# Attention and ternary layer on eight cores: the first stage's loads put into another order and other pieces

**Profiler page.** One profiled execution on the slowest core, in us unless ns is written; L12 is line 12 of the kernel. 1 busy time (PEld: TensorE's weight loads), 2 busy tenths in 40 slices (PEclk: granted clock), 3 DMA queues, 4 the chain that ended last, 5 costly groups with the idle time before them and its releaser, 6 DMA issues.

```text
span 1242.2 us, 18460 instructions; the slowest of 8 cores (1211.2 to 1242.2 us)
## 1 busy us (share of the span) xinstructions
PE 1105.3 (89%) x5416; PEld 513.5 (41%) x5416; DVE 755.3 (61%) x1685; ACT 525.5 (42%) x982; POOL 153.3 (12%) x285
## 2 busy tenths in 40 slices
PE   0699998999998989999989999988976589999996
PEld 0355543444444444444444444433432234444442
DVE  1576546787678678788778779759765702112111
ACT  0444423566366466566566566546644500000000
POOL 2000000101101111111111111110111002211111
PEclk9999998888889999999999999989988789999998
DMA  9945112957857986866986886994797397974551
GB/s 178 247 151 176 42 26 72 184 104 148 155 119 159 137 166 140 163 161 135 162 187 126 167 189 137 151 174 107 146 175 111 73 341 168 234 252 136 164 159 68
DMA packets 228258, 189.10 MB, mean 152 GB/s; under 512 B 184504, under 2 KB 184632, under 8 KB 226112
## 3 DMA queue, kind: packets, MB, share of 16 engines
q1 hardware_dynamic: 202144, 108.18, 41.7%
q0 software_dynamic: 26016, 79.74, 26.9%
HBM read 122.83 MB, written 41.98 MB: 133 GB/s over the span
## 4 chain that ended last, share of the span: by engine, by line
PE 71%; DMA 11%; DVE 7%; issue 6%; SPq 3%; ACT 2%; DVEq 0%; ACTq 0%; POOLq 0%; POOL 0%
PE ps_t L617 15%; PE ps_j L617 13%; PE ps_s L740 9%; PE ps_t L717 5%; PE ps_j L740 4%; PE ps_t L740 4%; PE ps_s L699 4%; PE ps_s L700 4%; PE ps_s L617 4%; DMA pt<-es 3%; DMA y_dram<-xy 3%; PE ps_s L603 3%; PE ps_j L717 2%; DMA xt<-X 2%; SPq L436 2%
## 5 line engine op out<-in xcount | busy, mean ns | idle before, releaser
L1057 ACT ACTIVATE es<-ps_s,nmx 128x128 bf16<-128x128 f32 (+15 forms) x128 | 149.1, 1165 | 218.9 <-DVE nmx L941 184.1
L941 DVE TENSOR_REDUCE nmx<-ps_s 128x1 f32<-128x128 f32 (+15 forms) x128 | 164.9, 1289 | 76.0 <-PE ps_s L702 75.9
L1045 ACT ACTIVATE eg<-kpb,nmg,qp 128x128 bf16<-128x128 bf16 (+14 forms) x120 | 148.7, 1239 | 75.4 <-DVE es L957 75.3
L699 PE MATMUL ps_s<-kT,qT 128*128 128x512 bf16 (+2 forms) x320 | 119.7, 374 | 50.5 <-ACT es L1057 48.6
L617 PE MATMUL ps_t<-xnT,qf 128*128 128x512 bf16 x512 | 123.0, 396 | 6.3 <-DMA qf<-tern 6.3
L617 PE MATMUL ps_j<-xnT,qf 128*128 128x512 bf16 x512 | 121.8, 393 | 0.1
L617 PE MATMUL ps_j<-xnT,wq 128*128 128x512 bf16 x480 | 117.3, 401 | 0.0
L700 PE MATMUL ps_s<-kT,qT 128*128 128x512 bf16 (+2 forms) x320 | 116.8, 377 | 0.0
L617 PE MATMUL ps_t<-xnT,wq 128*128 128x512 bf16 x480 | 114.6, 394 | 0.0
L957 DVE TENSOR_TENSOR es<-es,eg 128x128 bf16<-128x128 bf16 (+15 forms) x128 | 92.8, 725 | 13.7 <-DVE es L955 0.5
L968 DVE TENSOR_TENSOR yb<-ps_s,yb 128x512 f32<-128x512 f32 x32 | 20.2, 685 | 121.4 <-PE ps_s L740 116.5
(11 more groups left out here) (161 smaller groups left out, 1612.7 us busy)
## 6 DMA issues: line engine op xcount, KB each, us to landing
xt<-X SPq DMA_DIRECT2D x16, 1024.0 KB, 7.1
wf<-WF POOLq DMA_DIRECT2D x32, 512.0 KB, 6.8
xy<-XT SPq DMA_DIRECT2D x64, 256.0 KB, 4.7
y_dram<-xy POOLq DMA_DIRECT2D x64, 256.0 KB, 4.6
yb<-y_dram SPq DMA_DIRECT2D x64, 256.0 KB, 6.3
OUTT<-yb POOLq DMA_DIRECT2D x64, 256.0 KB, 3.8
wq<-WQ POOLq DMA_DIRECT2D x32, 256.0 KB, 9.4
ao_dram<-ao POOLq DMA_DIRECT2D x64, 128.0 KB, 3.3
```

The lines of the kernel that those rows point to most:

```text
L699: pe.matmul(o, q0, kT[:, k0:k0 + w], start=True, stop=False)
L941: ve.reduce_max(nmx[s % 2][:], ps_s[:, b0:b0 + (s % NT + 1) * 128], AX.X, negate=True).then_inc(v_mx, 1)
L1045: ac.activation(e[:, 0:kl - 128], kpb[h % 2][:, 0:kl - 128], AF.Exp, bias=nmg[:, s:s + 1], scale=qp[:, s:s + 1], accum_out=sm[:, 2:3])
L1057: ac.activation(es[s % 3][:, 0:kl], ps_s[:, b0:b0 + kl], AF.Exp, bias=nmx[s % 2][:], accum_out=sm[:, 0:1]).then_inc(a_es, 1)
```

**Starting point.**

| what | us |
|---|---|
| time before, median of 3 (1221.65 to 1337.32) | 1229.24 |
| span of the profiled execution, slowest of 8 cores (1211.2 to 1242.2) | 1242.2 |
| TensorE busy in it | 1105.3 (89%) |
| VectorE busy | 755.3 (61%) |
| ScalarE busy | 525.5 (42%) |
| first small work of VectorE (head scales) | 20.78 |
| first transposes of TensorE | 33.82 |

**Reference program.**

```python
xn = _layernorm(x, axis=-1)
# attention branch
q = (x @ Wq).reshape(Bn, Tn, H, DH).transpose(0, 2, 1, 3)
k = (x @ Wk).reshape(Bn, Tn, KVH, DH).transpose(0, 2, 1, 3)
v = (x @ Wv).reshape(Bn, Tn, KVH, DH).transpose(0, 2, 1, 3)
q = _apply_rope(q, cos, sin)
k = _apply_rope(k, cos, sin)
...
out = jax.nn.softmax(scores, axis=-1) @ v          # causal
geo = qp[..., :, None] * kp[..., None, :]          # first 3 channels of q, k on a direction per head
geo_out = jax.nn.softmax(geo, axis=-1) @ v
out = out + scales * jax.lax.stop_gradient(geo_out - out)
...
return out @ Wo
# ternary branch: weights quantised to -1, 0, 1 by row
q_weight = ternary_quantize(weight)
return jnp.einsum('bsi,oi->bso', x, q_weight) + bias
# layer
x = x + _L0_attn_ref(xn, ...) + _L0_ffn_ref(xn, ...)
```

**Patch.** The X tile 0 is loaded first, in two halves with a semaphore each; the identity follows, then tile 1; tile 2 waits for the second piece of WV; the other five tables come after tile 8. GpSimd waits for the first half of tile 0 before it starts WV, and WV has one semaphore per piece, which the V job of tile 0 waits for piece by piece. WK is laid out on the host by the quarter of the key columns that one K job uses, and quarter q is loaded when 3 + q tiles are normalised. WQ and WF wait for later tiles. The work on the head scales moves behind the tile loop, and ScalarE does one square root on a constant ahead of its loop.

```diff
@@ -238,7 +238,7 @@
     inp("X", [T, C], F32)
     inp("XT", [C, T], F32)
     inp("WQ", [H, 128, NCH * 256], F32)
-    inp("WK", [128, NCH * 512], F32)
+    inp("WK", [4, 128, NCH * 128], F32)
     inp("WV", [128, NCH * 512], F32)
     inp("WO", [4, 128, NCH * 512], F32)
     inp("WF", [C, C], F32)
@@ -312,6 +312,7 @@
         bst = [new(f"bst{k}", 24, F32) for k in range(2)]
         st = [new(f"st{k}", 8, F32) for k in range(2)]
         thr = new("thr", 2, F32)
+        warm = new("warm", 2, F32)
         qp = new("qp", H * NT, F32)
         nmg = new("nmg", H * NT, F32)
         tqa = new("tqa", 4, F32)
@@ -353,10 +354,12 @@
             return ps_t[n % 2][:, :].bitcast(BF16)
 
 
+        d_id = sem("d_id")
         d_const = sem("d_const")
+        d_xh = sem("d_xh")
         d_xt = [sem(f"d_xt{k}") for k in range(3)]
-        d_wv = sem("d_wv")
-        d_wk = sem("d_wk")
+        d_wv = [sem(f"d_wv{k}") for k in range(4)]
+        d_wk = [sem(f"d_wk{k}") for k in range(4)]
         d_wq = sem("d_wq")
         d_wf = sem("d_wf")
         d_cs = [sem(f"d_cs{k}") for k in range(4)]
@@ -409,15 +412,19 @@
 
         @block.sync
         def _(sp):
-            for dst, src in ((ident, "ident"), (dirs, "dirs"), (maskS, "maskS"), (maskG, "maskG"),
-                             (hs, "HS"), (bias, "BIAS")):
-                sp.dma_start(out=dst[:], in_=ap[src][:]).then_inc(d_const, 16)
-
-            for tt in range(NT):
+            sp.dma_start(out=xt[0][:, 0:1024], in_=ap["X"][0:128, 0:1024]).then_inc(d_xh, 16)
+            sp.dma_start(out=xt[0][:, 1024:2048], in_=ap["X"][0:128, 1024:2048]).then_inc(d_xt[0], 16)
+            sp.dma_start(out=ident[:], in_=ap["ident"][:]).then_inc(d_id, 16)
+            for tt in range(1, NT):
+                if tt == 2:
+                    sp.wait_ge(d_wv[1], 16)
                 if tt >= 3:
                     sp.wait_ge(a_norm, tt - 2)
                 sp.dma_start(out=xt[tt % 3][:], in_=ap["X"][tt * 128:(tt + 1) * 128, :]
                              ).then_inc(d_xt[tt % 3], 16)
+                if tt == 8:
+                    for dst, src in ((dirs, "dirs"), (maskS, "maskS"), (maskG, "maskG"), (hs, "HS"), (bias, "BIAS")):
+                        sp.dma_start(out=dst[:], in_=ap[src][:]).then_inc(d_const, 16)
                 if tt % 4 == 3:
                     sp.dma_start(out=cs[tt // 4][:], in_=ap["CS"][tt // 4]).then_inc(d_cs[tt // 4], 16)
 
@@ -498,12 +505,13 @@
 
         @block.gpsimd
         def _(gp):
+            gp.wait_ge(d_xh, 16)
             for q in range(4):
                 gp.dma_start(out=wv[:, q * 2048:(q + 1) * 2048],
-                             in_=ap["WV"][:, q * 2048:(q + 1) * 2048]).then_inc(d_wv, 16)
+                             in_=ap["WV"][:, q * 2048:(q + 1) * 2048]).then_inc(d_wv[q], 16)
             for q in range(4):
-                gp.dma_start(out=wk[:, q * 2048:(q + 1) * 2048],
-                             in_=ap["WK"][:, q * 2048:(q + 1) * 2048]).then_inc(d_wk, 16)
+                gp.wait_ge(a_norm, 3 + q)
+                gp.dma_start(out=wk[:, q * 2048:(q + 1) * 2048], in_=ap["WK"][q]).then_inc(d_wk[q], 16)
 
             def load_wq(h, q):
                 gp.dma_start(out=wq[:, q * 1024:(q + 1) * 1024],
@@ -526,9 +534,10 @@
                              in_=xy[k % 3][:]).then_inc(d_y[k % 3], 16)
 
             for q in range(4):
+                gp.wait_ge(a_norm, 8 + q)
                 load_wq(0, q)
             for q in range(2):
-                gp.wait_ge(a_norm, 9 + q)
+                gp.wait_ge(a_norm, 12 + q)
                 load_wf(0, q)
             copied(gp, JOB[("KP", 3)])
             gp.dma_start(out=kp_dram, in_=kprow[0:H, :]).then_inc(d_kp, 16)
@@ -596,9 +605,10 @@
                 n = JOB[("V", tt)]
                 turned(pe, TURN[("x", tt, 0)])
                 turned(pe, TURN[("x", tt, 1)])
-                pe.wait_ge(d_wv, 16 * 4)
                 o = open_job(n)
                 for c in range(NCH):
+                    if tt == 0 and c % 4 == 0:
+                        pe.wait_ge(d_wv[c // 4], 16)
                     lo = (tt // 4) * NCH * 512 + c * 512 + (tt % 4) * 128
                     m = pe.matmul(o, xnT[:, lo:lo + 128], wv[:, c * 512:(c + 1) * 512],
                                   start=c == 0, stop=c == NCH - 1)
@@ -619,8 +629,8 @@
                     m.then_inc(p_job, 1)
 
             def k_job(tb, mth):
-                by_block(("K", tb, mth), lambda c: wk[:, c * 512 + mth * 128:c * 512 + mth * 128 + 128],
-                         0, NCH, lambda: pe.wait_ge(d_wk, 16 * 4))
+                by_block(("K", tb, mth), lambda c: wk[:, mth * 2048 + c * 128:mth * 2048 + c * 128 + 128],
+                         0, NCH, lambda: pe.wait_ge(d_wk[mth], 16))
 
             def q_part(key, c0, c1):
                 _, h, tb, half = key
@@ -642,7 +652,7 @@
                     m = pe.matmul(o[:, j:j + 1], qT[:, lo:lo + 128], dirs[:, h:h + 1], start=True, stop=True)
                 m.then_inc(p_job, 1)
 
-            pe.wait_ge(d_const, 16 * 6)
+            pe.wait_ge(d_id, 16)
             for tt in range(NT + 1):
                 if tt < NT:
                     pe.wait_ge(a_norm, tt + 1)
@@ -660,6 +670,8 @@
 
             for tb in range(4):
                 pe.wait_ge(v_rp, 4 * ROPE[("k", tb, 1)] + 4)
+                if tb == 0:
+                    pe.wait_ge(d_const, 16 * 5)
                 o = open_job(JOB[("KP", tb)])
                 for kv in range(KVH):
                     k0 = kcol(kv, 0, tb * 512)
@@ -770,10 +782,7 @@
 
         @block.vector
         def _(ve):
-            ve.wait_ge(d_const, 16 * 6)
-            hs2v = hs2[:].rearrange("p (a b) -> p a b", b=2)
-            ve.tensor_scalar(hs2v[:, :, 0], hs[:], -1.0, 1.0, ALU.mult, ALU.add).then_inc(v_hs, 1)
-            ve.tensor_copy(hs2v[:, :, 1], hs[:]).then_inc(v_hs, 1)
+            ve.memset(warm[:, 0:1], 1.0).then_inc(v_hs, 1)
 
             def turn_x(tt):
                 n = TURN[("x", tt, 1)]
@@ -837,10 +846,15 @@
                 if tt < NT:
                     x, b, t = xt[tt % 3], bst[tt % 2], st[tt % 2]
                     v0 = 5 * tt
-                    ve.wait_ge(d_xt[tt % 3], 16 * (tt // 3 + 1))
+                    if tt == 0:
+                        ve.wait_ge(d_xh, 16)
+                    else:
+                        ve.wait_ge(d_xt[tt % 3], 16 * (tt // 3 + 1))
                     if tt >= 2:
                         ve.wait_ge(a_norm, tt - 1)
                     for q in range(4):
+                        if tt == 0 and q == 2:
+                            ve.wait_ge(d_xt[0], 16)
                         i = ve.bn_stats(b[:, 6 * q:6 * q + 6], x[:, q * 512:(q + 1) * 512])
                     i.then_inc(v_st, 1)
                     ve.wait_ge(v_st, v0 + 1)
@@ -861,6 +875,10 @@
                     rope(("k", (tt - 7) // 4, (tt - 7) % 4 // 2))
                 if 14 <= tt < 18:
                     ternary(0, tt - 14)
+            ve.wait_ge(d_const, 16 * 5)
+            hs2v = hs2[:].rearrange("p (a b) -> p a b", b=2)
+            ve.tensor_scalar(hs2v[:, :, 0], hs[:], -1.0, 1.0, ALU.mult, ALU.add).then_inc(v_hs, 1)
+            ve.tensor_copy(hs2v[:, :, 1], hs[:]).then_inc(v_hs, 1)
             for kv in range(2):
                 rope(("k", 3, kv))
 
@@ -995,6 +1013,8 @@
                     ac.wait_ge(d_qf, 16 * o)
                 ac.activation(tern[:], wf[:], AF.Abs, accum_out=thr[:, 0:1]).then_inc(a_abs, 1)
 
+            ac.wait_ge(v_hs, 1)
+            ac.activation(warm[:, 1:2], warm[:, 0:1], AF.Sqrt)
             for tt in range(NT + 2):
                 if tt < NT:
                     t = st[tt % 2]
@@ -1082,7 +1102,7 @@
         return np.ascontiguousarray(w.reshape(-1, 128, NCH * n))
 
     base = {
-        "WQ": by_partition(wq, 256), "WK": by_partition(wk, 512)[0], "WV": by_partition(wv, 512)[0],
+        "WQ": by_partition(wq, 256), "WK": by_partition(wk, 128), "WV": by_partition(wv, 512)[0],
         "WO": by_partition(wo, 512), "WF": wf, "BIAS": bias, "HS": hs_rep,
         "CS": _CONSTS["CS"], "ident": _CONSTS["ident"],
         "dirs": _CONSTS["dirs"], "maskS": _CONSTS["maskS"], "maskG": _CONSTS["maskG"],
```

**Outcome.** The kernel now needs 0.59% less time.

The changed kernel takes 1222.2 us, median of 19 executions, where the kernel before takes 1229.49 in as many; the ratio is 0.9941, with a 95% interval of 0.9915 to 0.9966. That is 7 us less (4 to 10), where 21, less a little, were forecast.

The account below looks back on a forecast made before the run. Loads bound only the start, TensorE the rest: first turn 13 us, four steps to 38, about 2 more, so fifth turn at 40 instead of 61. About 1227 less 21, less a little, gave 1207; predicted 1208 us, range 1198 to 1222.

Parts of the forecast that it names:

- a gain of some 21 us in the first stage: Start of the kernel: fifth turn (tile 4 transposed by TensorE) at 40 us instead of 61, passed on to the end.
- Tile 0 alone: First X tile, 1.05 MB, loaded without competition: landed near 8 us, first turn near 13 us.
- The rates: Transfers at the start: hardware queue about 318 GB/s, casting queue about 163 GB/s of all engines; WV takes 13 us.
- its last piece, forecast at some 24 us: Last piece of WV, which V of tile 0 waits for, at some 24 us.
- The rival that the prediction feared: WK quarters take over 12.0 us, TensorE stalls at four tiles, the 21 us are eaten: 1236 us; no separate chance given.
- a total of transfers until the fifth turn: Five X tiles 16.5 us, WV 13, first WK quarter 3: about 33 us, some 35 with the start.
- a chain of four equal steps: First to fifth turn: four steps of 6.33 us from 13 give 38 us.
- The term of 2 us: Added before the fifth turn for tile 2's wait on half of WV and V of tile 0's on its last piece.
- The base: Time of the kernel before, the middle of the lower two measured times, taken as about 1227 us.

**Why the prediction was wrong.**

**The main cause.** The forecast was a gain of some 21 us in the first stage, handed on whole to the end, and the first stage gave 9.6: the first scores matmul came at 190.80 instead of 200.43 (medians of the eight cores). The whole kernel gained 7 us, 4 to 10 by its interval, which holds the 9.6. Most of the missing part went in one step. On core 6 TensorE turned tile 2 15.47 us after tile 1; in the kernel before that step took 6.29. WV's load, which the kernel before had behind it when tile 0 came (its last piece landed at 20.5 us, tile 0 at 26.2), now stands between tile 1 and tile 2 and takes 13.1 us of all transfer engines. With three of WV's four pieces left out (and tile 2's load waiting for the one that is left) the first scores came at 182.38 and the kernel took 0.9846 of the time before (0.9803 to 0.9888), instead of 0.9941.

**Step by step, core 6.** The turn of tile 0 came 20.56 us sooner. The step to tile 1 was the same. The step to tile 2 gave back 9.18 us. The steps to tiles 3 and 4 took 6.31 and 8.17 us, where they had taken 8.17 and 6.23: together nothing. The step to tile 5 took 9.36 instead of 7.83 and gave back 1.5 more. 20.56 less 9.18, less 1.53, less 0.13 of small differences, is the 9.72 us by which this core's first scores came sooner (190.51 instead of 200.23), and from the sixth turn on no step differs.

**What was right.** Tile 0 alone was to be complete near 8 us and turned near 13: it was, at 8.18 (start of the last statistics) and 13.26. The rates were right: WV in 13 us of all engines was forecast, 13.1 measured; its last piece, forecast at some 24 us, was taken up at 26.88. What is saved at the start does arrive at the end: TensorE is busy without a gap from the first K job (55.49 us) to 188.36, and with three quarters of WV left out the first scores came 18.1 us and the end 19 us (14 to 24) before those of the kernel before. The rival that the prediction feared, a quarter of WK that takes over 12 us, did not come: on core 6 the quarters took 9.8 to 11.7 us, and TensorE waited for none of them, nor for WQ or WF.

**The step that failed.** The prediction set a total of transfers until the fifth turn beside a chain of four equal steps, took the longer, the chain, and added 2 us for tile 2's wait on half of WV and for V of tile 0. That holds only if each tile is there when its step begins. Counted up to tile 2 alone the same rates say otherwise: three X tiles, 3.15 MB at 318 GB/s, are 9.9 us, and WV is 13, so by this estimate the last of them is in some 23 us after the start, whichever it is. The turn of tile 2 stands behind all of them, since TensorE does V of tile 0, which needs the whole of WV, before it. Here tile 2 was the last: its statistics began at 27.80, and its turn came 7.3 us later, at 35.11, where the forecast's terms (13, two steps of 6.33, and 2) put it near 27.7. The term of 2 us measured 9.2.

Two smaller errors lie on top. One of the four steps takes 8.2 us and not 6.3, in both kernels. After the change it is the one to tile 4, and the chain that ended last shows why: VectorE takes the statistics of tile 4, whose load was in at 34.6 us, only after its copy of V of tile 1, and TensorE does that V after the turn of tile 2 (start us, us, what):

```profile
36.97 4.62 PE ps_s L613 x16
...
41.69 0.06 DVE vt L828
...
42.30 2.47 DVE bst L858 x4
```

And TensorE did the fifth turn and the V job behind it at a lower clock. In windows of core 6 after the change (us, busy by engine with TensorE first, granted clock, DMA share, GB/s):

```profile
45.00:49.00 4.00, 0.93 (x5) 0.20 (x3) 3.79 (x10) 2.75 (x3) 0.00 (x0) 1.00 1.02 258
49.00:51.00 2.00, 1.41 (x14) 1.44 (x15) 0.79 (x3) 0.65 (x2) 0.53 (x1) 0.61 0.73 127
51.00:53.00 2.00, 2.00 (x10) 0.94 (x8) 0.92 (x3) 0.32 (x1) 0.00 (x0) 0.54 0.81 233
53.00:55.00 2.00, 2.00 (x11) 0.88 (x10) 0.00 (x0) 2.00 (x2) 0.00 (x0) 1.00 1.06 269
```

After 3.66 us of waiting the granted clock was 0.61 and 0.54, near its 1.2 GHz level. The 16 transposes took 1.86 us there; in the kernel before the same turn took 1.05.

Of the 11.3 us that are missing on this core (21 less 9.7), the term of 2 us has 7.2, the long step 1.8, the lower clock 1.5, and roundings the rest. The base was off as well: the middle of the lower two times (1221.65 and 1229.24) is 1225.4 and not "about 1227", and the median of all 19 is 1229.49. Of the 14.2 us between the forecast of 1208 and the measured 1222.2, which lies 0.2 us above the stated range, 2.5 lie between 1227 and 1229.49, and 11.7 in the gain.

**Not the wait that was added.** The load of tile 2 waits for WV's second piece, and this wait stands in the chain that ended last. With it alone taken out, tile 2 was there 7.4 us sooner, but WV's last piece came at 36.68 us instead of 26.88, and the first scores at 191.78, no sooner than the 190.80 with the wait. With the hold on WV taken out instead, tile 1 was late and the first scores came at 190.81. Three orders of the same bytes end together, within 1 us. The queues share the engines, and neither is stopped: with the wait out the X queue's share of the first 30 us rose from 49.1 to 56.5%, and the casting queue's fell from 43.7 to 36.6%. The Trainium skill says in "DMA: Bandwidth & Descriptors", section "Queues, rings and completion order", that each DMA engine goes round robin between the queues that have work for it, packet by packet. These shares agree with that: a load that is asked for early takes its turns from whatever is under way.

**The fixed order of TensorE has its part.** V of tile 0 needs all of WV and stands before the turn of tile 2, which needs none. With the three first V jobs put behind the turn of tile 3 (and VectorE's copies of them behind the statistics of tile 4), and the wait out, the same bytes gave first scores at 186.16, 4.6 us sooner than the change did and 5.6 us sooner than with the wait out alone. About half of the 9.2 us can thus be had back with no byte saved, by the order of the two engines' jobs; what each of them gives by itself was not tried.

**Which part of the change earned the gain.** Neither half earns it alone: with WK, WQ and WF early again, the rest as changed, the first scores came at 197.18, 3.3 us of gain. With these late alone, in the kernel before, they came at 197.91, 2.5 us of gain. Both together give 9.6, and 3.3 and 2.5 add up to 5.8 only. In the kernel before WK and WQ did little harm, since from tile 0 on the pace was that of the engines (27.1 us for four steps, 26.7 with them held back); once tile 0 is early, they are in the way of tiles 2 and 4, whose statistics on core 6 began at 31.05 and 48.22 us with these loads early and at 27.80 and 42.30 without.

**What to carry to other kernels.**

When loads are put in order of use, lay the bytes out along the order of the consumer, step by step, and take at each step the later of "its bytes are in" and "the step before is done"; a total of bytes beside a total of steps hides a tile that waits in the middle. Moving one load ahead of another that the same job needs gained nothing here: X before WV and WV before X ended within 1 us of each other, while WK, WQ and WF, which aren't needed yet, moved back were worth 6.4 us. And where an in-order engine does a job with late bytes before one with early bytes, try that order before tuning the waits of the queues: here it gave 4.6 us, and the waits gave none.

**What the runs showed of the hardware that was not expected.**

- The granted clock and the time of the transposes do not always go together. In the window from 13 to 16 us of the changed kernel the granted clock is 1.00, yet 16 transposes take 1.86 us, as long as they take at 0.54 to 0.61; the same 16 take 1.06 at 41.42 us. It holds for the kernel before too, 1.87 us at 33.82 with 1.00 granted.

```profile
13.00:16.00 3.00, 1.86 (x16) 1.63 (x16) 2.79 (x8) 0.32 (x2) 0.00 (x0) 1.00 1.02 165
```

  The V job behind the second turn is slow too at a granted clock of 1.00: 4.85 us for 12 matmuls at 21.30 us, where 16 take 3.62 at 42.31. What sets the pace of this first work was not tried.
- WV asked for 4.4 us sooner, at once, did not delay tile 0 that was already in the queue (8.76 us instead of 8.18 for its second half) but tile 1 (20.98 instead of 12.34). Why it fell on the second tile alone was not tried.
